# Query and key projections of a 16-expert routed attention layer: seven block products per expert in place of eight

## The diff under test

The two channel blocks, two column blocks (queries, keys) and two halves of 200 tokens make a 2x2 by 2x2 block product, which took four 400-column matmuls per expert (eight block products). It is now computed in the form of Strassen and Winograd: seven products of 128x128 by 200 columns per expert, accumulated over the experts in seven quarter accumulators. Four of them take sums of tokens (four 128x200 operations on VectorE per expert, `sum_tokens`, two buffers), four take sums of weights (one 128x256 and two 128x128 operations on GpSimd per expert and half, `sum_weights`). After the 16 experts of a half ScalarE copies four accumulators out, and seven 128x200 operations on VectorE put queries and keys together (`join_products`). Values are computed as before. The query scale moves into the softmax's exponential, and the PSUM banks of this stage are dealt out anew.

```diff
--- before.py
+++ after.py
@@ -45,10 +45,18 @@
 TEXT_BANK = (5, 6, 7, 2)
 LAST_PART = ((0, slice(0, HT)), (1, slice(0, HT // 2)), (1, slice(HT // 2, HT)))
 LAST_BATCHES = ((0, 1, 2, 3), (4, 5), (6, 7))
-LAST_BANK = (0, 3, 0)
+LAST_BANK = (3, 0, 3)
 COPIES = 12
-RESULT = ((0, 0), (1, 0), (2, 0), (3, 0), (6, 0), (6, D), (3, 0), (3, D))
+RESULT = ((0, 0), (1, 0), (2, 0), (3, 0), (6, 0), (6, D), (7, 0), (7, D))
 GROUPS = (((2, 4), (4, 8), (8, 16), (0, 2)), ((0, 2), (2, 8), (8, 16)))
+QT = HT // 2
+SPREAD_BANK = (5, 3)
+GATE_BANK = (4, 5)
+SUM_BANK = (0, 5)
+V_BANK = (4, 1)
+REST_BANK = (3, 0)
+SCORE_BANK = (3, 6)
+TURNED_BANK = (4, 7)
 MAGIC = 12582912.0
 EPS = 1e-5
 BIG = 1e30
...
@@ -249,6 +257,8 @@
         at[0] = 0
         w_bc = [cut(E1 * HT).rearrange("p (e t) -> p e t", e=E1) for _ in range(2)]
         p_w = [kvT_cols[:, u * 768:(u + 1) * 768].rearrange("p (k n) -> p k n", k=2) for u in range(NP)]
+        p_s = [kvT_cols[:, NP * 768 + u * 512:NP * 768 + (u + 1) * 512].rearrange("p (i n) -> p i n", i=4)
+               for u in range(NP)]
         o_all = kvt_region[:, 0:E1 * D].rearrange("p (e n) -> p e n", e=E1)
         wT = w_a[0:E1, 0:T]
         at_r = [0]
...
@@ -265,6 +275,8 @@
         lprobsT = cut_r(HT)[0:N].rearrange("p (b n) -> p b n", b=4)
         oT = [cut_r(HT) for _ in range(2)]
         yT = cut_r(2 * HT).rearrange("p (k t) -> p k t", k=2)
+        x_s = [cut_r(4 * QT).rearrange("p (i t) -> p i t", i=4) for _ in range(2)]
+        m_out = cut_r(4 * QT).rearrange("p (i t) -> p i t", i=4)
         assert at_r[0] <= 11552 and at[0] <= STAGE
 
 
...
@@ -535,7 +547,20 @@
             reduce_all(5, 16, RMAX)
             reduce_all(6, 20, RMAX)
 
+            def sum_weights(n):
+
+                w, s = p_w[n % NP], p_s[n % NP]
+                pool.wait_ge(S[f"p_in{n % NP}"], 16 * (n // NP + 1))
+                pool.tensor_tensor(s[:, 0:2, :], w[:, :, HE:2 * HE], w[:, 0, 0:2 * HE].rearrange("p (i n) -> p i n", i=2),
+                                   ALU.subtract).then_inc(S["pool_step"], 1)
+                pool.wait_ge(S["pool_step"], 3 + 3 * n + 1)
+                pool.tensor_tensor(s[:, 2, :], w[:, 1, HE:2 * HE], s[:, 0, :], ALU.subtract).then_inc(S["pool_step"], 1)
+                pool.wait_ge(S["pool_step"], 3 + 3 * n + 2)
+                pool.tensor_tensor(s[:, 3, :], s[:, 2, :], w[:, 1, 0:HE], ALU.subtract).then_inc(S["pool_step"], 1)
+
             for h in range(2):
+                for n in range(NP) if h == 0 else range(NP, E1 - 2):
+                    sum_weights(n)
                 at_h = slice(h * HT, (h + 1) * HT)
                 pool.wait_ge(S["wT_out"], h + 1)
                 pool.dma_start(d["w_dram"][:, at_h], wT[:, at_h]).then_inc(S["wT_stored"], 16)
...
@@ -543,6 +568,8 @@
                 for g, (e0, e1) in enumerate(GROUPS[h]):
                     pool.dma_start(w_bc[h][:, e0:e1], d["w_dram"][None, e0:e1, at_h].to_broadcast([P, e1 - e0, HT]))\
                         .then_inc(S[f"wb_in{h}{g}" if g < 3 else "wb_first"], 16)
+            for n in range(E1 - 2, 2 * E1):
+                sum_weights(n)
 
 
         @block.vector
...
@@ -1160,10 +1187,42 @@
                 dve.tensor_tensor(x_w[n % NW], xT[:, :, at_h], w_bc[h][:, None, e, :].to_broadcast([P, 2, HT]),
                                   ALU.mult).then_inc(S["xw_done"], 1)
 
+            def sum_tokens(h, e):
+
+                n = E1 * h + e
+                x_n, s_n = x_w[n % NW], x_s[n % 2]
+                early, late = slice(0, QT), slice(QT, HT)
+                if n >= 2:
+                    dve.wait_ge(S["qkv_mm"], n - 1)
+                dve.wait_ge(S["xw_done"], 4 * n + 2)
+                dve.tensor_tensor(s_n[:, 0, :], x_n[:, 0, late], x_n[:, 1, late], ALU.add)
+                dve.tensor_tensor(s_n[:, 1, :], x_n[:, 0, early], x_n[:, 0, late], ALU.subtract)\
+                    .then_inc(S["xw_done"], 1)
+                dve.wait_ge(S["xw_done"], 4 * n + 3)
+                dve.tensor_tensor(s_n[:, 2, :], s_n[:, 0, :], x_n[:, 0, early], ALU.subtract).then_inc(S["xw_done"], 1)
+                dve.wait_ge(S["xw_done"], 4 * n + 4)
+                dve.tensor_tensor(s_n[:, 3, :], x_n[:, 1, early], s_n[:, 2, :], ALU.subtract).then_inc(S["xw_done"], 1)
+
+            def join_products(h):
+
+                q, k = qkvT[h][0], qkvT[h][1]
+                m1, m2, m5, m7 = (m_out[:, i, :] for i in range(4))
+                m6, m3 = (psum[SUM_BANK[h] + 2][:, i * QT:(i + 1) * QT] for i in range(2))
+                m4 = psum[REST_BANK[h]][:, 0:QT]
+                dve.wait_ge(S["qkv_mm"], E1 * (h + 1))
+                dve.wait_ge(S["qkv_out"], 4 * h + 2)
+                dve.tensor_tensor(q[:, 0:QT], m1, m2, ALU.add)
+                link(dve.tensor_tensor(m1, m1, m6, ALU.add))
+                dve.tensor_tensor(m2, m1, m7, ALU.add)
+                link(dve.tensor_tensor(m1, m1, m5, ALU.add))
+                dve.tensor_tensor(q[:, QT:HT], m2, m4, ALU.subtract)
+                dve.tensor_tensor(k[:, QT:HT], m2, m5, ALU.add)
+                dve.tensor_tensor(k[:, 0:QT], m1, m3, ALU.add).then_inc(S["qkv_out"], 1)
+
             def attention_maxima(h):
 
                 dve.wait_ge(S["ls_mm"], h + 1)
-                scores = psum[6][0:N, 0:HT].rearrange("p (b n) -> p b n", b=4)
+                scores = psum[SCORE_BANK[h]][0:N, 0:HT].rearrange("p (b n) -> p b n", b=4)
                 link(dve.tensor_reduce(lmax[:, :], scores, AX.X, ALU.max))
                 dve.tensor_tensor(lprobs, scores, lmax[:, :, None].to_broadcast([N, 4, N]), ALU.subtract)\
                     .then_inc(S["lsub"], 1)
...
@@ -1208,26 +1267,35 @@
             gate_logits(0)
             gate_weights(0)
             weigh_tokens(0, 0)
+            sum_tokens(0, 0)
             weigh_tokens(0, 1)
+            sum_tokens(0, 1)
             third_residual(1)
             last_variance(1)
             weigh_tokens(0, 2)
+            sum_tokens(0, 2)
             last_normalise(1)
             token_norm(1)
             for e in range(3, E1):
                 weigh_tokens(0, e)
+                sum_tokens(0, e)
                 if e == 4:
                     gate_logits(1)
                 if e == 6:
                     gate_weights(1)
             for e in range(E1):
                 weigh_tokens(1, e)
+                if e == 1:
+                    join_products(0)
+                sum_tokens(1, e)
                 if e == 4:
                     attention_maxima(0)
                 if e == 5:
                     attention_norm(0)
             for e in range(E1):
                 weigh_heads(0, e)
+                if e == 2:
+                    join_products(1)
                 if e == 5:
                     attention_maxima(1)
                 if e == 6:
...
@@ -1514,23 +1582,24 @@
                 act.wait_ge(S["lg_vec"], h + 1)
                 act.activation(soft[:, bs, :], soft[:, bs, :], ACT.Exp).then_inc(S["lg_exp"], 1)
                 act.wait_ge(S["wT_mm"], h + 1)
-                act.copy(wT[:, h * HT:(h + 1) * HT], psum[7 if h == 0 else 4][0:E1, 0:HT]).then_inc(S["wT_out"], 1)
+                act.copy(wT[:, h * HT:(h + 1) * HT], psum[GATE_BANK[h]][0:E1, 0:HT]).then_inc(S["wT_out"], 1)
 
             def projections_out(h):
 
                 act.wait_ge(S["qkv_mm"], E1 * (h + 1))
-                for j in (2, 0, 1):
-                    act.activation(qkvT[h][j], psum[3 * h + j][:, 0:HT], ACT.Copy,
-                                   scale=float(HE) ** -0.5 if j == 0 else 1.0).then_inc(S["qkv_out"], 1)
+                for i in range(2):
+                    act.copy(m_out[:, 2 * i:2 * i + 2, :],
+                             psum[SUM_BANK[h] + i][:, 0:HT].rearrange("p (i t) -> p i t", i=2)).then_inc(S["qkv_out"], 1)
+                act.copy(qkvT[h][2], psum[V_BANK[h]][:, 0:HT]).then_inc(S["qkv_out"], 1)
 
             def attention_out(h):
 
                 act.wait_ge(S["vt_mm"], h + 1)
                 act.copy(v_tok, psum[2][0:N, :].rearrange("p (b h) -> p b h", b=4)).then_inc(S["vt_out"], 1)
                 act.wait_ge(S["lsub"], h + 1)
-                act.activation(lprobs, lprobs, ACT.Exp).then_inc(S["lexp"], 1)
+                act.activation(lprobs, lprobs, ACT.Exp, scale=float(HE) ** -0.5).then_inc(S["lexp"], 1)
                 act.wait_ge(S["lturned"], h + 1)
-                act.copy(lprobsT, psum[7][0:N, 0:HT].rearrange("p (b n) -> p b n", b=4)).then_inc(S["lturn_out"], 1)
+                act.copy(lprobsT, psum[TURNED_BANK[h]][0:N, 0:HT].rearrange("p (b n) -> p b n", b=4)).then_inc(S["lturn_out"], 1)
                 act.wait_ge(S["lpv_mm"], h + 1)
                 act.copy(oT[h], psum[2][:, 0:HT]).then_inc(S["o_ready"], 1)
 
...
@@ -2053,8 +2122,6 @@
             def second_product(b):
 
                 bank, at = RESULT[b]
-                if b == 6:
-                    pe.wait_ge(S["x3_done"], 4)
                 pe.matmul(psum[bank][0:N, at:at + D], offset, f2_sum, start=True, stop=False)
```

(85 more changed lines are left out.)

## What the kernel has to compute

```python
def moe_proj(p):                             # p: 16 experts x 256 channels x 128
    y = jnp.einsum('nc,ech->neh', x, p)
    return jnp.einsum('ne,neh->nh', w, y)
q = moe_proj(q_proj).reshape(b, t, -1)
k = moe_proj(k_proj).reshape(b, t, -1)
v = moe_proj(v_proj).reshape(b, t, -1)
scores = jnp.einsum('bth,bsh->bts', q, k) / jnp.sqrt(jnp.asarray(h, q.dtype))
attn = jax.nn.softmax(scores, axis=-1)
o = jnp.einsum('bts,bsh->bth', attn, v).reshape(n, h)
z = jnp.einsum('ne,nh->enh', w, o)
out = jnp.einsum('enh,ehc->nc', z, o_proj)
```

## Where the time went without the edit

| | |
|---|---|
| time, median of 3 | 606.35 us |
| profiled execution: its own time, its span | 607.36 us, 605.5 us |
| TensorE busy (matmul) | 589.9 us, 97% of the span |
| TensorE weight load busy (overlaps matmul) | 402.9 us, 67% |
| VectorE busy | 322.0 us, 53% |
| ScalarE busy | 219.2 us, 36% |
| GpSimd busy | 76.7 us, 13% |
| granted TensorE clock, mean | 0.997 of full speed |

### Profiler output for the unedited kernel

The page is one execution under the profiler, slowest core; times in us unless marked ns, Lnnn a source line. Parts: engine busy times, 40 slices in busy tenths (PEclk is TensorE's granted clock), DMA queues, the critical chain, the costliest instruction groups (busy, mean ns, idle before and its releaser), DMA issues.

```text
span 605.5 us, 9673 instructions
## 1 busy us (share of the span) xinstructions
PE 589.9 (97%) x3783; PEld 402.9 (67%) x3783; DVE 322.0 (53%) x786; ACT 219.2 (36%) x513; POOL 76.7 (13%) x76
## 2 busy tenths in 40 slices
PE   9999999999999999999999989999999999999997
PEld 7656344544456767999999758677655555555687
DVE  1995767587875755222222779884452223131454
ACT  3554556566673364222212375682200010001100
POOL 0042101114005302222221000002001000000000
PEclk9899999999999999999999999999999999999999
DMA  8920000002001563999996100701723833220000
GB/s 187 304 103 1 17 2 1 7 31 56 2 1 27 200 210 108 337 345 329 339 353 220 37 2 1 244 1 27 286 89 97 308 100 104 79 78 1 0 28 27
DMA packets 25691, 71.03 MB, mean 117 GB/s; under 512 B 5270, under 2 KB 13062, under 8 KB 21814
## 3 DMA queue, kind: packets, MB, share of 16 engines
q1 hardware_dynamic: 21910, 58.15, 29.6%
q0 software_dynamic: 3744, 12.38, 6.2%
HBM read 65.02 MB, written 5.49 MB: 116 GB/s over the span
## 4 chain that ended last, share of the span: by engine, by line
PE 83%; DVE 7%; ACT 6%; DMA 2%; issue 1%; SPq 1%; DVEq 0%; POOL 0%
PE bank L2126 21%; PE bank L1597 11%; PE bank L1929 8%; PE bank L1942 8%; PE bank L1752 7%; PE bank L2162 7%; PE bank L1726 5%; PE bank L1770 3%; DMA region<-in_ctxT 2%; PE bank L1695 2%; ACT region L1487 2%; PE bank L1758 2%; ACT region L1493 1%; DVE nmax L1036 1%; ACT kvT L1429 1%; PE bank L1576 1%
## 5 line engine op out<-in xcount | busy, mean ns | idle before, releaser
L2126 PE MATMUL bank<-region,kvT 128*128 128x400 f32 x372 | 126.2, 499 | 0.0
L2126 PEld LDWEIGHTS bank<-region,kvT 128*128 128x128 f32 x372 | 70.2, 190 | 52.5 <-issue 0.2
L734 DVE TENSOR_REDUCE nmax<-bank 100x2 f32<-100x722 f32 x64 | 55.2, 905 | 24.9 <-PE bank L1726 24.5
L1160 DVE TENSOR_TENSOR region<-xT,stage 128x800 f32<-128x800 f32 x30 | 29.6, 991 | 71.3 <-PE bank L2126 71.2
L1929 PEld LDWEIGHTS bank<-stage,region 128*128 128x128 f32 x448 | 52.1, 192 | 1.4 <-issue 0.8
L1929 PE MATMUL bank<-stage,region 128*128 128x128 f32 x448 | 52.4, 275 | 0.5 <-ACT stage L1422 0.5
L1942 PE MATMUL bank<-region,stage 128*128 128x256 f32 x224 | 50.7, 379 | 0.0
L1942 PEld LDWEIGHTS bank<-region,stage 128*128 128x128 f32 x224 | 41.5, 190 | 5.1
L2162 PE MATMUL bank<-region,kvt 128*128 128x200 f32 (+1 forms) x192 | 44.5, 389 | 0.3 <-DVE region L1188 0.3
L1445 ACT ACTIVATE stage<-bank,stage 128x128 f32<-128x128 f32 x56 | 16.0, 368 | 67.1 <-PE bank L1929 56.3
L2162 PEld LDWEIGHTS bank<-region,kvt 128*128 128x128 f32 x192 | 33.5, 190 | 9.3 <-DVE region L1188 0.6
(11 more groups left out here) (345 smaller groups left out, 933.3 us busy)
## 6 DMA issues: line engine op xcount, KB each, us to landing
region<-in_e_w SPq DMA_DIRECT2D x28, 1024.0 KB, 6.0
kvT<-in_p_qkv SPq DMA_DIRECT2D x32, 384.0 KB, 3.1
stage<-w_dram POOLq DMA_DIRECT2D x2, 1600.0 KB, 14.0
stage<-in_t_f SPq DMA_DIRECT2D x1, 2048.0 KB, 15.5
kvt<-in_p_o SPq DMA_DIRECT2D x1, 2048.0 KB, 8.6
stage<-in_e_b SPq DMA_DIRECT2D x14, 128.0 KB, 7.5
region<-in_ctxT SPq DMA_DIRECT2D x3, 541.5 KB, 15.4
stage<-w_dram POOLq DMA_DIRECT2D x3, 400.0 KB, 5.0
```

The source lines that it names most:

```text
L734: dve.tensor_reduce(nmax[:, b % 2, at_h:at_h + 9:8], banks[0:N, bank:bank + 2, 0:M], AX.X, ALU.max, negate=True)\
L1160: dve.tensor_tensor(x_w[n % NW], xT[:, :, at_h], w_bc[h][:, None, e, :].to_broadcast([P, 2, HT]), ALU.mult).then_inc(S["xw_done"], 1)
L2126: ins = pe.matmul(psum[3 * h + j][:, 0:HT], p_w[n % NP][:, k, j * HE:(j + 1) * HE], x_w[n % NW][:, k, :], start=e == 0 and k == 0, stop=e ...
```

## Expected

The prediction took TensorE to bound the projections: 9.3 us saved over 32 experts, less 1.3 us that comes back, leaves a gain of 8.0 us and a time of 598.3 us, range 596.3 to 602.5 us.

## Timing with the edit

Faster: a run takes 1.2% less time than it did.

The changed kernel takes 599.23 us (median of five runs, 597.44 to 599.62) against 606.35 us; the ratio is 0.9879 with a 95% interval of 0.9867 to 0.989, 7.3 us less by the ratio. The profiled execution took 597.44 us, with a span of 595.3 us. It is the quickest of the five, and the profiled one of before (607.36 us) was slower than that kernel's median, so the two spans differ by 10.2 us where the times differ by 7.3 us.

What follows compares the result with a forecast made beforehand.

Steps and rivals of the forecast that it cites:

- TensorE's columns as the limit: Projections: TensorE bounds the stage, with no idle time before its matmuls; VectorE mostly waits for it; 4.03 us an expert.
- The size of the gain: Projections: an expert takes 3.74 us, 0.29 us less, which makes 9.3 us over the 32 experts.
- a 200-column record: Projections: fourteen per expert, each put at 0.171 us; 0.175 us in the output projection, half a 400-column record 0.168 us.
- What comes back: Third weighing, second half's gate and wait for the joining together take 1.3 us off the gain.
- The joining of queries and keys: Second half's attention waits for some seven VectorE operations of 0.37 us, for up to 0.5 us.
- Weighing the tokens for the third expert: The first two experts' sums push the third weighing to about when TensorE wants it, perhaps 0.5 us.
- The second half's gate: Token sums have only two buffers, so this gate may cost a little more; no separate size given.
- VectorE and GpSimd slow each other: Projections: a way to the other side; at 4.2 us an expert about 612 us; slower by over 0.2% had chance 0.05.

Runs made afterwards that it cites:

- the changed kernel's second run: The changed kernel measured once more with nothing altered, beside the follow-up kernels on one chip: 599.00 us (six runs), ratio 0.9876; its profiled execution took 598.75 us.

## Afterwards

### Why the prediction was right

The gain comes from TensorE. The forecast was 598.3 us (596.3 to 602.5), and the measured time is 599.23 us: 7.3 us gained where 8.0 us were forecast.

**What bounds the stage.** The forecast took TensorE's columns as the limit, since the query, key and value projections showed no idle time before their matmuls and VectorE mostly waited. That held. Per expert, eight 400-column records at 0.336 us gave way to fourteen 200-column records at 0.169 us, and the pace fell from 4.03 to 3.71 us. With both kinds of sums left out the projections took 124.80 us against 134.89 us before, 10.1 us less, with TensorE busy all the time. When one more 200-column product per expert was put back, with everything else of the change kept, the kernel took 609.47 us, 3 us more than the 606.43 us of before on the same chip, and 1.5 us more when only runs at the same granted clock are compared. So neither the new banks nor the order brought the gain.

**The size of the gain.** The forecast had 0.29 us an expert and 9.3 us in all; it was 10.1 us. The term was short because a 200-column record was put at 0.171 us, between half of a 400-column one (0.168 us) and the 0.175 us of a group with some starved time in it, and it is 0.169 us; over 448 records that is 0.9 us. That the short matmuls would not be held up by their weight loads was right: weight loads are busy for 105.8 of the 124.80 us without the sums, and TensorE is never idle there. But there is hardly room left: within a row of fourteen short records the weight loads are busy for 2.56 us and the matmuls for 2.53 us. What a narrower product would cost, no run shows.

**What comes back.** The forecast took off 1.3 us; the two traces of the changed kernel show 1.6 and 2.2 us (8.5 and 7.9 us left of 10.1). By the second this term was mis-sized by two thirds, and its parts were partly the wrong ones. That 0.8 us too little gain and up to 0.9 us too little payback cancelled is luck; without it the forecast would have missed by about 1 us.

- The joining of queries and keys from the seven products was to cost up to 0.5 us before the attention scores. It cost nothing: the stretch from the first output projection to the end is 51.64 to 51.67 us with it and 51.68 us in the kernel before.
- Weighing the tokens for the third expert came late, as forecast, but cost 0.34 us of TensorE's time, not 0.5. It costs the same without the weight sums, and nothing when the token sums go too.
- The second half's gate was to cost a little more. It did: behind it TensorE waited for weighed tokens, 0.4 us in one trace and 0.8 us in the other, which costs 0.55 and 0.96 us with the lost overlap of its records. Without the weight sums it costs nothing.
- The gate of the first half was not in the forecast. GpSimd sums the weights of the first four experts from about 405 to 412 us, just when VectorE normalises and gates the first half on TensorE's path. One 100x4 operation of this gate took 0.67 us there, and 0.17 us with GpSimd silent. This stretch grew from 18.26 us to 18.82 and 18.97 us, and without weight sums it is 18.27 us.

**The two engines at once.** That VectorE and GpSimd slow each other stood in the forecast only as the way in which the kernel could get slower, to about 612 us if VectorE needed 4.2 us an expert. The slowing is there, but it is smaller. A 128x200 operation takes 0.36 us with GpSimd silent and up to 0.89 us beside it. An expert costs VectorE 2.95 us of operations on average, below TensorE's 3.71 us. So in the steady part the slowing is hidden, and it shows only where VectorE has a gate to do as well. With the weight sums gone the kernel took 596.84 us against 599.00 us; 1.8 us of that is in the two stretches, and 1.8 us is also the difference at the same clock: 0.70 us at the first gate and 1.11 us in the projections. This is the main part of the payback; the token sums by themselves are 0.4 us.

**Where the times and the stretches differ.** From the second text product on, behind which everything that the change touches lies, the traces of before and of the changed kernel's second run show a gain of 7.9 us, and the times 7.3 us. Two things lie between them. One is the granted clock: over the runs of one chip at 0.999 or more of full speed, the kernel before took 606.4 us and the changed one 598.7 us, 7.7 us less. A trace with a lower mean clock shows where it is lost: after TensorE had waited 1.46 us for input, the clock was 0.61 from 18 to 22 us, in code that was not changed. The other is time outside the span: 1.8 us before and 2.0 to 2.3 us after the change. What that second part is stays open.

### What to carry to other kernels

Where TensorE is busy without a gap and the matmuls are long enough for their weight loads to hide, the gain of fewer products is the count of columns saved times the measured pace, and here it arrived in full once the sums were out of the way (10.1 us); the rows of before gave it to within a tenth (9.3 us). Price the sums by their durations with both engines working, since the two stretched each other's instructions here (0.36 us became up to 0.89 us), and look for the payback not in the steady part but where the helping engine also carries a serial chain for TensorE, even one that lies ahead of the stage when helper work is issued early. When two profiled executions differ by more than the times do, compare stretches that begin at the first changed instruction, and times of runs with the same granted clock.

### What the runs showed of the hardware

VectorE waits for the whole instruction of GpSimd, and not for a share of it. From the second trace of the changed kernel (start us, us, engine, instruction):

```profile
436.53 0.72 POOL L554 TENSOR_TENSOR kvT<-kvT 128x256 f32<-128x256 f32 x1 [0.21 <-DMA kvT<-in_p_qkv]
436.57 0.90 DVE L1204 TENSOR_TENSOR region<-region 128x200 f32<-128x200 f32 x1
...
438.84 0.72 POOL L554 TENSOR_TENSOR kvT<-kvT 128x256 f32<-128x256 f32 x1 [0.53 <-DMA kvT<-in_p_qkv]
438.87 0.78 DVE L1148 TENSOR_TENSOR small<-consts,far 100x64 f32<-100x64 f32 x1
```

GpSimd began 0.04 and 0.03 us earlier. The VectorE instructions, 0.37 and 0.22 us long when alone, ended 0.22 and 0.09 us after GpSimd's did. A 64-element operation thus took 0.78 us. The Trainium skill, SBUF — State Buffer, section "Who interferes with whom", says that a VectorE instruction with two SBUF inputs contends with a GpSimd instruction that reads SBUF, and that the one that comes second is blocked for the whole of the other. By that rule, the traces agree: all four token sums have two SBUF inputs, and they run at 0.36 to 0.37 us once GpSimd's reads are gone. Not only they are held: the 100x4 TENSOR_SCALAR of the first gate, with one tensor input, took 0.67 us beside GpSimd and 0.17 us without, and ended 0.03 us after GpSimd's instruction. It goes the other way as well: GpSimd's 128x128 subtraction takes 0.46 us in the median and 1.08 us at 456.53 us in the first trace of after, where it began during an 800-element operation of VectorE and ended 0.31 us after it. That operation had itself been held by the subtraction before (1.24 us, against 0.98 when undisturbed).

```profile
455.99 0.46 POOL L557 TENSOR_TENSOR kvT<-kvT 128x128 f32<-128x128 f32 x1
456.06 1.24 DVE L1187 TENSOR_TENSOR region<-xT,stage 128x800 f32<-128x800 f32 x1
456.53 1.08 POOL L559 TENSOR_TENSOR kvT<-kvT 128x128 f32<-128x128 f32 x1
```

In all five cases the held instruction ends after the other by its own undisturbed length less 0.13 to 0.15 us: 0.22 for 0.37, 0.09 for 0.22, 0.03 for 0.17, 0.85 for 0.98 and 0.31 for 0.46 us. So the wait covers all but a short beginning, and the cost of a meeting is what is left of the other engine's instruction, less those 0.14 us (an estimate from these rows).
